# An LSTM kernel whose TensorE loop gets a fixed place in the instruction fetch blocks

### What is the reference?

```python
mid = gelu(x @ base_down + (x @ a2) @ b2.T)
x = x + x + mid @ base_up.T + (mid @ b1) @ a1.T
xz = x @ Wx + b
def step(carry, xz_t):
    prev_h, prev_c = carry
    z = xz_t + prev_h @ Wh
    ai, af, ao, ag = jnp.split(z, 4, axis=1)
    next_c = sigmoid(af) * prev_c + sigmoid(ai) * tanh(ag)
    next_h = sigmoid(ao) * jnp.tanh(next_c)
    return (next_h, next_c), next_h
out = x + scan(step, ...)
```

### Which lines change?

```diff
-                with nc.Fori(0, NBLK // 2, engines=[mybir.EngineType.PE], hint_back_edge=True) as r:
+                with nc.Fori(0, NBLK // 2, engines=[mybir.EngineType.PE], hint_back_edge=True,
+                             head_slot={mybir.EngineType.PE: 104}) as r:
```

### Where does the old version spend its time?

One profiled execution on the slowest core, in us unless ns is written; L12 is line 12 of the kernel. 1 busy time (PEld: TensorE's weight loads), 2 busy tenths in 40 slices (PEclk: granted clock), 3 DMA queues, 4 the chain that ended last, 5 costly groups with the idle time before them and its releaser, 6 DMA issues.

```text
span 4238.3 us, 189048 instructions
## 1 busy us (share of the span) xinstructions
PE 4085.0 (96%) x76261; PEld 3293.3 (78%) x76261; DVE 2618.3 (62%) x14664; ACT 1647.7 (39%) x7215; POOL 425.3 (10%) x1375
## 2 busy tenths in 40 slices
PE   4899999999999999999999999999999999999998
PEld 2588787887878788787878878788787878878787
DVE  3256666666666666666666666666666666666665
ACT  0134443443434344444444444344443434434343
POOL 0101010111101011010010100001010000111011
PEclk8999999999999999999999999999999999999999
DMA  9400000000000000000000000000000000000000
GB/s 293 155 10 13 7 12 13 13 10 13 13 6 13 13 10 13 13 8 10 13 13 10 13 13 6 13 13 13 11 13 8 10 13 13 10 13 13 6 13 18
DMA packets 41319, 93.78 MB, mean 22 GB/s; under 512 B 11992, under 2 KB 11992, under 8 KB 39424
## 3 DMA queue, kind: packets, MB, share of 16 engines
q1 hardware_dynamic: 37200, 77.16, 6.0%
q0 software_dynamic: 608, 4.26, 0.4%
q10 hardware_dynamic: 2640, 0.08, 0.0%
HBM read 64.09 MB, written 17.30 MB: 19 GB/s over the span
## 4 chain that ended last, share of the span: by engine, by line
PE 90%; DVE 4%; issue 2%; ACT 1%; POOL 0%; DVEq 0%; POOLq 0%
PE bank L762 44%; PE bank L744 25%; PE bank L705 6%; PE bank L727 5%; PE bank L774 5%; DVE zt L913 2%; PE bank L710 1%; PE bank L732 1%; PE bank L717 1%; PE bank L693 1%; PE bank L754 1%; DVE z L918 1%; DVE parts L925 1%; ACT gt L850 1%; PE bank L685 1%
## 5 line engine op out<-in xcount | busy, mean ns | idle before, releaser
L762 PE MATMUL bank<-wh_hi,h_st 128*32 128x256 f16 x32768 | 1871.3, 274 | 18.3 <-DVE h_st L954 18.2
L762 PE MATMUL bank<-wh_lo,h_st 128*32 128x256 f16 x32768 | 1860.2, 273 | 0.2 <-issue 0.2
L913 DVE STREAM_TRANSPOSE zt<-bank 128x256 f32<-128x256 f32 x2048 | 913.1, 446 | 961.3 <-PE bank L762 961.3
L850 ACT ACTIVATE gt<-z 128x64 f32<-128x64 f32 x2048 | 525.1, 256 | 1955.1 <-DVE z L918 1806.5
L744 PE MATMUL bank<-arena,wx_l 128*128 (+1 forms) x4224 | 1202.9, 407 | 52.8 <-issue 50.9
L762 PEld LDWEIGHTS bank<-wh_hi,h_st 128*32 128x32 f16 x32768 | 873.2, 97 | 283.5 <-DVE h_st L954 251.6
L744 PEld LDWEIGHTS bank<-arena,wx_l 128*128 128x128 f32 x4224 | 722.5, 190 | 331.0 <-issue 270.3
L762 PEld LDWEIGHTS bank<-wh_lo,h_st 128*32 128x32 f16 x32768 | 876.7, 97 | 17.1
L651 POOL COPY arena<-hc 128x32 f32 x1024 | 245.7, 240 | 3593.2 <-DVE hc L946 3593.2
L925 DVE SCALAR_TENSOR_TENSOR parts<-gt 128x32 f32<-128x32 f32 x2048 | 393.3, 192 | 242.8 <-ACT gt L850 242.8
L861 ACT ACTIVATE tc<-gt 128x16 f32<-128x16 f32 x2048 | 423.9, 207 | 276.2 <-DVE gt L932 276.2
(11 more groups left out here) (112 smaller groups left out, 1603.1 us busy)
## 6 DMA issues: line engine op xcount, KB each, us to landing
arena<-in_L_cond_W_dram SPq DMA_DIRECT2D x16, 2048.0 KB, 17.9
arena<-in_x_dram SPq DMA_DIRECT2D x288, 64.0 KB, 1.8
out_dram<-arena SPq DMA_DIRECT2D x264, 64.0 KB, 1.7
arena<-in_L_cond_Wh_dram SPq DMA_DIRECT2D x4, 1024.0 KB, 21.2
arena<-in_L_cond_Wx_dram POOLq DMA_DIRECT2D x4, 1024.0 KB, 21.3
arena<-in_L_cond_W_dram SPq DMA_DIRECT2D x1, 1024.0 KB, 5.5
arena<-in_L_cond_base_up_dram SPq DMA_DIRECT2D x1, 1024.0 KB, 10.2
based<-in_L_cond_base_down_dram SPq DMA_DIRECT2D x4, 256.0 KB, 17.7
```

Source lines behind the costliest of these rows:

```text
L762: mm = nc.tensor.matmul(z_bank[n_half][32 * q:32 * q + 4 * NB, 0:256], h_st[:, parity, kb, :], wh_v[part][:, kb, :, q, 64 * n_half:64 * n_ ...
L850: nc.scalar.activation(gt[half][:, 0:8, :], z[half][:], ACT.Tanh, scale=gate_s).then_inc(gt_ok[half], 1)
L913: nc.vector.transpose(zt[half][:].rearrange("p a b -> p (a b)"), z_bank[half][:, 0:256]).then_inc(zt_ok[half], 1)
```

### How fast was the old version?

| what | value |
|---|---|
| median of 3 runs | 4246.62 us (4239.73 to 4251.41) |
| profiled execution | 4240.1 us, span 4238.3 us |
| TensorE busy (PE) | 4085.0 us, 96% |
| VectorE / ScalarE busy | 2618.3 us, 62% / 1647.7 us, 39% |
| mean granted TensorE clock | 0.987 |
| chain that ended last | PE 90%, DVE 4%, "issue" 2%, ACT 1% |
| instruction fetches, two queues | 629 (10.31 MB) and 242 (1.98 MB) |

### Did it help?

New time over old: 0.9823, so faster.

| kernel | median us | ratio to before (95% interval) |
|---|---|---|
| before | 4244.57 (4239.73 to 4251.41, 4 runs) | 1 |
| after | 4169.78 (4169.1 to 4171.02, 4 runs) | 0.9823 (0.9806 to 0.984) |

What follows compares the result with a forecast made beforehand. TensorE, busy 96% of the span, was taken to set the end; pauses and clock drops, 50.9 + 15 x 2.7 = 91 us, come off 4246.6, with some 6 us left for late fetches: 4162 us, 8 in 10 between 4148 and 4250.

Steps and rivals of the forecast that it cites:

- the back edges set what the change can bring: TensorE's loop: the change can touch only the 15 back edges, where TensorE stands still for 50.9 us in all.
- Which block was late: Second back edge: block at 719.6 us read as the hinted head's, that at 722.8 as the one behind, asked for late.
- the head lay too near the end of its block: Loop's head before the change: too few instructions left in its block to cover a fetch of 3.2 to 3.6 us.
- the 152 instructions from slot 104 to the end of the block just cover a fetch: Head's block after the change: 152 instructions, about one time step, some 3.9 us of work, just cover the next fetch.
- the pauses go: Before the first matmul of each new pass: TensorE's 15 stops vanish, 50.9 us less.
- the clock drops go: Behind each back edge: the low granted clock after the pause vanishes, 2.7 us each, 15 times.
- fetches a little late: Back edges after the change: some 6 us of the gain left off for fetches still a little late.
- The other side: Back edges: useless block at 719.6, pause stays, second stall 15 x 1.5 us, 4270 us; slower by over 0.3%: 0.13.

### Why was the prediction right, and where it missed?

**The cause of the measured 74.8 us.** TensorE's instructions are fetched in blocks of 256, as many as it starts in the mean from one 16.4 KB fetch to the next, and their places are the slots 0 to 255. A pass of TensorE's loop has 9547 instructions, so the slot of the loop's first instruction, its head, also fixes the slot of the loop-closing branch. Once in each of 15 back edges TensorE's sequencer stood in that branch and waited for the block of the head. With the hint that block was fetched once the pass was in its last block: it began to move 0.8 to 1.6 us after the first instruction of that block had started at slots 184, 0 and 104, and 2.6 to 3.0 us after it at slot 176. Before, the branch lay close behind that boundary, so the fetch started only about when the branch was reached, and the branch took 3416 ns in the median. With the head at slot 104 the branch has 178 instructions of the last block ahead of it, and it took 362 ns. The head was put at three other slots, and at slot 104 the hint was left out. The table says for each kernel when the head's block began to move, counted from the moment when the branch was reached (lowest to highest of the 15 back edges). Which block a fetch brings is inferred from its place in time:

| head | branch at slot | the head's block began to move | branch, median ns | kernel, us |
|---|---|---|---|---|
| kernel before | not shown | 0.56 to 1.56 us behind the branch | 3416 | 4244.6 |
| slot 184 | 2 | 0.95 to 1.20 us behind | 3588 | 4248.0 |
| slot 0 | 74 | 0.16 us ahead to 0.55 us behind | 2593 | 4220.9 |
| slot 104, the change | 178 | 2.72 to 3.38 us ahead | 362 | 4169.8 |
| slot 176 | 250 | 3.50 to 3.93 us ahead | 362 | 4176.8 |
| slot 104, no hint | 177 | 0.94 to 1.46 us behind | 3534 | 4244.0 |

From slot 184 to slot 176 the head moves by eight instructions, and the branch from just behind a boundary to just ahead of one: that alone made 71.3 us.

**That the back edges set what the change can bring: right.** TensorE was busy 96% of the span and stood still 15 times for 50.9 us in all before a pass's first matmul. The 15 passes became 75.2 us shorter, from 3752.0 to 3676.8 us, while the wait for the recurrence's state stayed at 18 us.

**Which block was late: wrong.** Around the second back edge of the kernel before, one instruction block moved at 719.6 us and another at 722.8. The prediction read the first as the head's, there in time, and the second as the one behind the head that the work waited for. The first was the head's, but it was the late one: the branch was reached at 718.8 and lasted until 722.2, ahead of the pass's first instruction. That another block moved just as work resumed was its consequence: in every kernel the next block moved 0.6 to 1.3 us after the branch ended.

**That the head lay too near the end of its block, and that the 152 instructions from slot 104 to the end of the block just cover a fetch: wrong.** What had to be covered was at the other end of the loop. With 80 instructions left in the head's block (slot 176) the 15 passes took 3678.6 us, against 3676.8 with 152; with 256 left (slot 0) they took 4202.0 - 470.2 = 3731.8. The forecast came out near the measured time because slot 104 is good for the end of the loop too, which the prediction did not look at: that was luck. By its own reason it would have called slot 0 good as well.

**That the pauses go: nearly right.** The 50.9 us at the back edges became 3.8, 0.25 at each, where the branch keeps its 362 ns. That is 47.1 us of the forecast 50.9. At the first entry of the loop TensorE now stands still for 1.8 us before its first matmul, but the kernel before waited there for 1.5 us too, for VectorE.

**That the clock drops go: right, but mis-sized.** The prediction took 2.7 us a back edge, 41 us in all, from one edge. That edge was a long one. In the kernel before the granted clock fell to 0.50 at 14 of the 15 back edges. It stayed there for 3.4 us at nine of them and for 6.8 us at five, this one among them. These are two of the rows behind it, ten microseconds around the third and the fifth edge:

```profile
970.00:980.00 10.00, 6.74 (x96) 5.16 (x85) 3.64 (x20) 2.44 (x11) 0.69 (x2) 0.83 0.03 7
...
1470.00:1480.00 10.00, 6.67 (x84) 4.99 (x76) 2.40 (x15) 1.96 (x8) 0.69 (x2) 0.66 0.03 7
```

A mean of 0.83 is 1.7 us lost and one of 0.66 is 3.4. What the change won back is read from TensorE's busy time, which fell by 27.3 us for the same matmuls. Pauses and clock, 47.1 + 27.3 = 74.4 us, account for the 75.2 by which the 15 passes became shorter. The forecast of 4162 us was 8 too low mainly by this term: it was some 13 us too large, and the median of before came out 2 us under the 4246.6 that the forecast started from. The 3.8 us of pauses that stayed were covered by the 6 us that the forecast had left for fetches a little late.

**The other side: it did not come.** The prediction's way to a slower kernel was that the block at 719.6 is a useless one behind the loop, that the pause stays whatever the slot, and that a second fetch stall comes in each pass. The kernel without the hint behaves so in part: a block moved about 3 us ahead of the branch and was of no use, and the pause stayed whole, 51.2 us, although the head was at slot 104. With the hint the pause went, and no second stall was seen.

### What carries over to other kernels?

In a long loop with a hinted back edge, look at the record of the branch itself: if it takes microseconds, count the instructions of a pass, work out the slot of the branch, and choose the head's slot so that the branch lies deep in its last block. Here 74 instructions of small matmuls were too few and 178 were enough; nothing between them was tried. Code added ahead of such a loop can shift the branch across a boundary without a change in any computation: eight slots more of padding cost 71.3 us of 4176.8 here, 1.7%. Code added in the loop shifts the branch too, by the same count, though no run tried it. So comparisons of two versions should hold the slot fixed or look at the branch first.

### What did the runs show of the hardware that was not expected?

- Eight slots of placement were worth 71 us of 4248.
- With the head at slot 0, pauses of 2.1 to 2.8 us still brought the granted clock down to 0.50 for 3.4 us at 13 of the 15 back edges; at the other two, with pauses of 2.4 and 2.1 us, it stayed at 1.00. Behind the 0.25 us gaps of slot 104 it always stayed at 1.00.
- A block's transfer is not the whole wait. A block took 1.0 us to move in the median. But in the four kernels whose fetch was late, the branch ended 2.3 to 3.0 us after the head's block began to move, at every one of their back edges.
- Eighty instructions in the head's block were enough (slot 176), though the block behind it moved only 1.0 to 1.7 us after the branch was reached. How few would still do was not tried.
